# Low parts of layer 1's weights: a negated copy on ScalarE and an accumulating DMA in place of a subtraction on GpSimd

### What does this kernel compute?

```python
x = x + tanh(g_xattn[0]) * long_convolution(ctx, ctx, layernorm(x), ssm_kernel, D, 8)
# layer 0: 64 experts of width 32, the best 6 for each token, at most 128 tokens each
x = x + tanh(g_ffn[0]) * (shared0(layernorm(x)) + routed0(layernorm(x)))
x = x + tanh(g_xattn[1]) * wkv(time_decay, time_first, layernorm(x), ctx)
# layer 1: 8 experts of width 176, the best 2, and a shared part of width 352
g = einsum('td,efd->etf', x, w_gate); u = einsum('td,efd->etf', x, w_up)
y = einsum('edf,etf->etd', w_down, silu(g) * u) weighted by the gates, plus the shared part
```

### What does the change do?

ScalarE now writes, after the high part of a piece of layer 1, the negated high part into the place of the low part. GpSimd no longer subtracts: it issues a DMA that reads the raw weights from HBM again and adds them to the negated high part. Each of the 21 transfers has a semaphore of its own, on which TensorE waits ahead of the first group that uses the piece. When the pieces are split, and in which order, stays as it is.

```diff
-        s1_hi, s1_lo = sem("s1_hi"), sem("s1_lo")
+        s1_hi, s1_neg = sem("s1_hi"), sem("s1_neg")
+        s1_lo = [sem(f"s1_lo{u}") for u in range(3 * NG1)]
...
             def low1(u):
-                pool.wait_ge(s1_hi, u + 1)
-                raw, hi, lo = split_at(u)
-                pool.tensor_tensor(lo, raw, hi.bitcast(F32), ALU.subtract).then_inc(s1_lo, 1)
+                pool.wait_ge(s1_neg, u + 1)
+                lo = split_at(u)[2]
+                pool.dma_start(lo, w1[:, u * UPB:(u + 1) * UPB], accum_op=ALU.add).then_inc(s1_lo[u], 16)
...
                 act.wait_ge(w1_in[u // 2], 16)
                 raw, hi, lo = split_at(u)
                 act.activation(hi, raw, ACT.Copy).then_inc(s1_hi, 1)
+                act.wait_ge(s1_hi, u + 1)
+                act.activation(lo, hi.bitcast(F32), ACT.Copy, scale=-1.0).then_inc(s1_neg, 1)
...
                 if n == NPAIR:
-                    pe.wait_ge(s1_lo, 2 * g + 2)
+                    pe.wait_ge(s1_lo[2 * g], 16)
+                    pe.wait_ge(s1_lo[2 * g + 1], 16)
...
                 if n == NPAIR:
-                    pe.wait_ge(s1_lo, 2 * NG1 + g + 1)
+                    pe.wait_ge(s1_lo[2 * NG1 + g], 16)
```

### What does the profiler show before the change?

The page is one execution under the profiler, slowest core; times in us unless marked ns, Lnnn a source line. Parts: engine busy times, 40 slices in busy tenths (PEclk is TensorE's granted clock), DMA queues, the critical chain, the costliest instruction groups (busy, mean ns, idle before and its releaser), DMA issues.

```text
span 336.7 us, 7032 instructions
## 1 busy us (share of the span) xinstructions
PE 328.7 (98%) x2626; PEld 320.4 (95%) x2626; DVE 218.2 (65%) x436; ACT 179.0 (53%) x284; POOL 206.8 (61%) x220
## 2 busy tenths in 40 slices
PE   6999899999999999999999999999999999999996
PEld 5888799999999999999999999999999999999996
DVE  4999999573644576967597673878398743522353
ACT  2359887352474368623866449563965226522232
POOL 4999689265883558737485757988694435333310
PEclk9999999999999999999999999999999999999999
DMA  5999999757542113220356741222120303042100
GB/s 148 331 412 389 234 216 212 153 133 238 154 136 65 33 29 106 61 66 0 98 156 189 228 134 40 62 64 53 28 78 20 96 16 95 31 81 54 41 33 31
DMA packets 27553, 39.95 MB, mean 119 GB/s; under 512 B 4288, under 2 KB 23424, under 8 KB 27520
## 3 DMA queue, kind: packets, MB, share of 16 engines
q1 hardware_dynamic: 26336, 32.93, 31.9%
q0 software_dynamic: 1152, 6.55, 9.6%
q10 hardware_dynamic: 32, 0.02, 0.0%
HBM read 38.12 MB, written 1.37 MB: 117 GB/s over the span
## 4 chain that ended last, share of the span: by engine, by line
PE 83%; DVE 10%; issue 4%; DMA 1%; DVEq 0%; ACT 0%; SPq 0%; ACTq 0%
PE U L981 48%; PE DN L1014 27%; DVE oc L1143 4%; PE M L846 3%; DVE prod L1136 2%; PE M L934 2%; DMA xs<-in_x 1%; DVE bstq L1094 1%; PE DN L889 1%; PE DN L890 1%; PE U L887 1%; PE U L890 1%; PE U L889 1%; PE DN L887 1%; DVE bst L1166 0%
## 5 line engine op out<-in xcount | busy, mean ns | idle before, releaser
L981 PE MATMUL U<-xT_hi,w_hi 128*128 128x256 f32 x488 | 127.2, 283 | 0.0
L981 PE MATMUL U<-xT_hi,w_lo 128*128 128x256 f32 x488 | 125.2, 280 | 0.0
L577 POOL TENSOR_TENSOR hT_lo<-av,hT_hi 128x512 fp32r<-128x512 f32 x55 | 75.7, 1376 | 55.8 <-ACT hT_hi L791 55.7
L981 PE MATMUL U<-xT_lo,w_hi 128*128 128x256 f32 x488 | 96.7, 280 | 0.0
L981 PEld LDWEIGHTS U<-xT_hi,w_hi 128*128 128x128 f32 x488 | 92.0, 189 | 0.6
L981 PEld LDWEIGHTS U<-xT_hi,w_lo 128*128 128x128 f32 x488 | 92.1, 189 | 0.2
L981 PEld LDWEIGHTS U<-xT_lo,w_hi 128*128 128x128 f32 x488 | 74.3, 188 | 0.0
L791 ACT ACTIVATE hT_hi<-av 128x512 fp32r<-128x512 f32 x60 | 37.9, 632 | 60.1 <-PE DN L1014 59.9
L1251 DVE TENSOR_TENSOR sil<-G,U 128x512 f32<-128x512 f32 x44 | 30.1, 684 | 56.0 <-PE U L981 48.9
L1014 PE MATMUL DN<-w_hi,hT_hi 128*128 128x256 f32 (+1 forms) x248 | 63.8, 290 | 0.1
L1014 PE MATMUL DN<-w_lo,hT_hi 128*128 128x256 f32 (+1 forms) x248 | 61.5, 281 | 0.0
(11 more groups left out here) (147 smaller groups left out, 481.0 us busy)
## 6 DMA issues: line engine op xcount, KB each, us to landing
G<-gate_rows SPq DMA_DIRECT2D x136, 64.0 KB, 2.1
w_raw<-in_w SPq DMA_DIRECT2D x8, 800.0 KB, 15.1
w_lo<-in_w POOLq DMA_DIRECT2D x8, 800.0 KB, 9.9
w_raw<-in_w SPq DMA_DIRECT2D x10, 512.0 KB, 4.3
G<-gate_rows SPq DMA_DIRECT2D x16, 128.0 KB, 3.1
tz<-taps_with_d SPq DMA_DIRECT2D x1, 1024.0 KB, 9.8
ct<-in_ctx_t SPq DMA_DIRECT2D x4, 256.0 KB, 4.9
out_x<-xs SPq DMA_DIRECT2D x8, 128.0 KB, 1.8
```

The lines of the kernel that those rows point to most:

```text
L577: pool.tensor_tensor(hT_lo[:, q % 2], av[:, q % AVR], hT_hi[:, q % 2].bitcast(F32), ALU.subtract).then_inc(hT_lo_ok, 1)
L981: mm = pe.matmul(dst, w[:, col + t * step:col + t * step + P], xp[:, n % 2, t, :], start=(i == 0), stop=(i == len(parts) - 1))
```

### How long did it take before?

| what | value |
| --- | --- |
| median of three runs | 338.69 us |
| the profiled execution | 338.44 us, span 336.7 us |
| TensorE matmul | busy 328.7 us (98%) |
| VectorE | busy 218.2 us (65%) |
| GpSimd | busy 206.8 us (61%) |
| ScalarE | busy 179.0 us (53%) |
| granted TensorE clock | full in all of the 40 slices |
| DMA moved | 39.95 MB, of it 6.55 MB on the software queue |

### Faster or slower?

New time over old: 1.017, so slower.

The changed kernel takes 344.84 us, the median of six runs (343.31 to 346.42), beside 338.59 us for the kernel before on the same chip: a ratio of 1.017, with a 95% interval from 1.0144 to 1.0196 (the two medians alone divide to 1.0185). It is about 6 us slower, above the forecast range, which ended at 340.4 us.

The account below looks back on a forecast made before the run. TensorE, with its own matmuls, was taken to bound the kernel through the 21 splits. All terms lay off the path and summed to 0, give or take half a microsecond: 338.6 us, range 337.7 to 340.4 us.

Parts of the forecast that it names:

- The step that failed: Through the 21 splits, each 0.63 us negation, about 13 us in all, fits into ScalarE's waits, off the path.
- a relief of GpSimd: 21 issues keep about 19 us of GpSimd's 29.1 us of subtractions, relieving it of perhaps 10, off the path.
- TensorE did set the pace: From 90 to 250 us TensorE is busy 159.47 of 160 us; curing every wait could return half a microsecond.
- it never waited for a low part: 256 KB transfers need at most 9.9 us; TensorE wants low parts about four groups later, leaving some 17 us slack.
- The strongest way to a slower end: 5.5 MB more delays VectorE's gate rows and layer 1's late weights; half-group stalls at four or five splits, about 348 us.

### Why was the prediction wrong?

No change was forecast, 338.6 us; the kernel measured 344.84 us, a ratio of 1.017.

Two things slow the kernel, about half each: ScalarE's 21 negations, in line at the start of layer 1, and a scan on VectorE that has to wait behind GpSimd's accumulating issues.

**The negations alone cost 2.9 us.** The step that failed said that a negation of 0.63 us fits into ScalarE's waits, because ScalarE was busy for only 95.85 of 160 us and waited 54.8 us for TensorE ahead of the hidden high parts. The size was right, 0.63 us each and 12.5 us in all, but the waits were somewhere else. In the kernel before, ScalarE works without a pause from 199.6 to 210.7 us, on normalization, exponentials, two table loads and activations, and pieces 11 to 13 of the 21 (counted from 0) are split inside that stretch. With the negations the activation that VectorE waits for came 1.2 us later and the next normalization 1.7 us later, and TensorE stopped for 0.76 us. With ScalarE's extra load put alone on the kernel before, each high part being written twice and the subtractions kept, it took 341.73 us in place of 338.87, and TensorE had three stops that it did not have before, of 0.76, 0.86 and 0.98 us.

**The other half is what the issues do to VectorE's running sum, the scan.** The forecast counted an issue as a relief of GpSimd, 0.9 us for 1.3, and put nothing in its sum for what waits behind it. The relief was there, 19.3 us for 29.1. But the scan, which took at most 2.33 us before, took 4.77 and 4.18 us. With GpSimd's subtraction put back for only the two pieces whose issue led up to those scans, and ScalarE's load unchanged, the scans took 2.19 and 1.87 us and the kernel 341.31 us, 3.5 us less than the changed one. Nearly all of it belongs to the first scan: with that one at 5.07 us and only the second short, the kernel took 344.66 us. About 1.2 us is TensorE's clock: after two stops of 0.60 and 1.17 us it was granted 0.53 from 234 to 236 us, near the lower of its two levels, 1.2 GHz, and 24 matmuls took 4.04 us where 2.88 is usual. This fall is in four of the six executions of the changed kernel; the other two took 343.31 and 343.90 us.

**The Trainium skill bears on the scan**, in its page "SBUF — State Buffer", section "SBUF: two separate sides". It says that a GpSimd operation that reads SBUF and a VectorE operation with two SBUF inputs share a pair of ports as an exclusive lock, and that whichever starts first has it for its whole instruction. The trace agrees where no issue is near: a scan took 1.23 us when GpSimd was idle as it started and 2.18 us when one operation of GpSimd was in progress, and the next of GpSimd's was then stretched to 2.21 us. It differs behind an issue, and there the measurement decides: the scan recorded from 216.00 us on was overtaken by an operation recorded from 217.80 us on.

**What held.** TensorE did set the pace up to 200 us, with no more waits than before, and it never waited for a low part: the 256 KB transfers landed in 4.6 us. The strongest way to a slower end, as it was forecast, was that the added 5.5 MB would delay the gate rows and the late weights. The DMA engines did become full, 0.96 busy from 180 to 200 us, yet TensorE was busy 20.00 of those 20 us. The gate rows landed in 2.1 us over the whole kernel as before; from 200 to 250 us those of 128 KB took 3.6 us in place of 3.0, and VectorE never waits for them there. It waited once for gate rows where it had not before, for 2.30 us at 97 us, without a stop of TensorE. With the 21 DMAs kept as plain copies and the negations left out, as much was moved, 45.45 MB, and the kernel took 339.09 us, a ratio of 1.0007, which can't be told from none. So the traffic is not the cause. With the change kept for only the 12 pieces that are split during layer 0, the kernel took 339.41 us, 0.5 us more.

**What stays open.** What the accumulating issues cost without the negations was not tried. The run with plain copies does not show it: its issues took 0.585 us and not 0.883, and its first scan stayed at 2.34 us. With pieces 11 to 13 alone put back as before the change, the kernel took 340.61 us. So the other negations and issues still cost 1.8 us, and no run divides that between them. Why the scan waits behind an issue is open too. It is not the recorded overlap of 0.3 us between GpSimd's operations: behind a plain issue there was none, and a scan still took 3.87 us.

### What carries over to other kernels?

A mean of busy time over 160 us does not say that an added 0.6 us fits: read the engine's own timeline at the places where the addition lands, above all where stages meet, and look for a stretch without idle time. An engine off the critical path whose line is full there hands its delay on. Check too what stands behind a DMA issue on GpSimd: a VectorE scan may wait for several of GpSimd's operations there and not for one.

### What did the runs show of the hardware that was not expected?

- Behind a DMA issue on GpSimd, a VectorE scan may get no turn among GpSimd's operations. It took 4.77 us when it waited for two operations and a second issue, 5.07 and 4.18 us when it waited for three operations, 6.69 us when it fell into a row of six and waited for five, and 3.87 us behind a plain issue, for three. In all five cases it ended 1.09 to 1.11 us after the last that it waited for. In the kernel before, which issues no DMA on GpSimd in layer 1, no scan took over 2.33 us.
- An accumulating issue of 256 KB took 0.883 us of GpSimd (median), and a plain one 0.585 us. Behind the accumulating one, GpSimd's operations are recorded as starting 0.3 us before the one ahead ends and as about 1.6 us long where 1.3 is usual, though from start to start they are 1.2 to 1.3 us apart as before. Behind the plain one they are recorded as usual.
- Two stops of TensorE, 0.60 and 1.17 us and 0.4 us of work between them, were followed by a granted clock of 0.53 and 0.62 in the next two stretches of 2 us. A single stop of 0.73 us at the same place, and one of 1.23 us at 267 us, left it at 1.00.
